# Reordering the prologue of a fused attention and expert layer: loads, statistics, casts and one fold

**Profiler page.** How to read it: one execution, slowest core, us unless ns; L and a number is a source line. 1 busy time by engine, 2 the same in 40 slices (tenths; PEclk the granted TensorE clock), 3 DMA queues, 4 the chain that set the end, 5 groups by cost and what they waited for, 6 DMA issues and landing times.

```text
span 919.6 us, 12631 instructions; the slowest of 8 cores (912.0 to 919.6 us)
## 1 busy us (share of the span) xinstructions
PE 885.1 (96%) x4345; PEld 393.0 (43%) x4345; DVE 431.1 (47%) x628; ACT 261.7 (28%) x396; POOL 272.8 (30%) x223
## 2 busy tenths in 40 slices
PE   3799899999999999999999999999999999999998
PEld 1344434444444444444444444444444444444433
DVE  1333633223321456726646654673664665451372
ACT  2577321331111531430521332133052142222100
POOL 2556510000000470453443246045244324500000
PEclk9799999999999999999999999999999999999998
DMA  8999928225443000021013013003001201101102
GB/s 256 302 343 339 320 97 128 56 46 92 92 110 120 1 1 1 24 109 53 1 69 115 1 46 138 1 24 125 36 1 69 114 2 48 45 1 46 46 0 92
DMA packets 13885, 80.72 MB, mean 88 GB/s; under 512 B 2816, under 2 KB 3456, under 8 KB 7680
## 3 DMA queue, kind: packets, MB, share of 16 engines
q1 hardware_dynamic: 12096, 68.87, 20.8%
q0 software_dynamic: 1728, 11.04, 7.1%
HBM read 74.17 MB, written 16.78 MB: 99 GB/s over the span
## 4 chain that ended last, share of the span: by engine, by line
PE 94%; DVE 3%; DMA 2%; issue 1%; ACT 1%; SPq 0%; DVEq 0%; ACTq 0%
PE pb L512 24%; PE pb L476 24%; PE pb L381 19%; PE pb L535 13%; PE pb L335 5%; DMA wqf<-wqkvT 2%; PE pb L326 2%; PE pb L492 1%; PE pb L486 1%; PE pb L321 1%; DVE rqk L660 1%; PE pb L542 1%; PE pb L527 1%; PE pb L520 0%; DVE wqc L614 0%
## 5 line engine op out<-in xcount | busy, mean ns | idle before, releaser
L956 ACT ACTIVATE hsb<-pb,r1bS 128x512 bf16<-128x512 f32 x128 | 87.8, 687 | 217.6 <-PE pb L476 217.5
L535 PE MATMUL pb<-P,UO 128*128 128x512 bf16 x512 | 123.1, 386 | 0.0
L476 PE MATMUL pb<-yn,AhF 128*128 128x512 bf16 x512 | 120.3, 379 | 1.4 <-DVE R1Tb L655 1.1
L512 PE MATMUL pb<-yn,R1Tb 128*128 128x512 bf16 x512 | 120.9, 379 | 0.2 <-DVE P L754 0.2
L512 PE MATMUL pb<-yn,AvFI 128*128 128x512 bf16 x512 | 121.0, 379 | 0.0
L476 PE MATMUL pb<-yn,AhI 128*128 128x512 bf16 x512 | 120.5, 379 | 0.0
L804 DVE TENSOR_TENSOR ybuf<-ybuf,pb 128x512 f32<-128x512 f32 x64 | 43.9, 685 | 139.2 <-PE pb L535 139.2
L737 DVE TENSOR_TENSOR_SCAN cumS<-onesCol,carry,pb 128x512 f32<-128x512 f32 x56 | 71.7, 1280 | 58.0 <-PE pb L512 58.0
L1111 POOL TENSOR_TENSOR yn<-ybuf,accM 128x512 bf16<-128x512 f32 x56 | 68.9, 1272 | 79.4 <-ACT accM L975 73.1
L1115 POOL TENSOR_TENSOR yn<-yn,ssb 128x512 bf16<-128x512 bf16 x56 | 63.0, 1162 | 45.5 <-ACT ssb L943 45.5
L476 PEld LDWEIGHTS pb<-yn,AhI 128*128 128x128 bf16 x512 | 49.9, 98 | 60.4 <-issue 0.5
(11 more groups left out here) (178 smaller groups left out, 918.7 us busy)
## 6 DMA issues: line engine op xcount, KB each, us to landing
ybuf<-xT SPq DMA_DIRECT2D x8, 2048.0 KB, 8.2
outT<-ybuf SPq DMA_DIRECT2D x32, 512.0 KB, 2.6
AvFI<-xT SPq DMA_DIRECT2D x8, 1024.0 KB, 13.8
AhF<-xT SPq DMA_DIRECT2D x4, 1024.0 KB, 18.0
AhI<-xT SPq DMA_DIRECT2D x4, 1024.0 KB, 21.1
AvFI<-R1T SPq DMA_DIRECT2D x4, 1024.0 KB, 12.4
AhF<-U SPq DMA_DIRECT2D x2, 1024.0 KB, 16.3
AhI<-U SPq DMA_DIRECT2D x2, 1024.0 KB, 18.6
```

The costliest lines, as they stand in the source:

```text
L476: i = e.matmul(bank[n % 2], w[:, c * D + jc * 128:c * D + (jc + 1) * 128], rch(yn[s % 2], c), start=(c == 0), stop=(c == NCH - 1))
L512: i = e.matmul(bank[k], w[:, c * KR + (kc % 4) * 128:c * KR + (kc % 4 + 1) * 128], rch(yn[s % 2], c), start=(c == 0), stop=(c == NCH - 1))
L535: i = e.matmul(bank[k], UO[:, kc * D + dc * 128:kc * D + (dc + 1) * 128], rch(P2, kc), start=False, stop=(kc == NCH - 1))
L956: e.activation(hsb[n % 6], bank[n % 2], AF.Gelu, bias=r1bS[:, k % 8:k % 8 + 1]).then_inc(S["gelu"], 1)
```

**Timings so far.**

| what | value |
|---|---|
| time, median of 3 runs | 923.56 us (921.84 to 1005.74) |
| the profiled execution's own time | 921.1 us |
| its span on the slowest core (5) | 919.6 us (cores: 912.0 to 919.6) |
| TensorE busy (PE) | 885.1 us, 96% |
| VectorE (DVE) / ScalarE (ACT) / GpSimd (POOL) busy | 431.1 / 261.7 / 272.8 us |
| PE busy from 0 to 20, 20 to 30, 30 to 40 us | 6.23 / 4.48 / 9.20 us |
| PE busy from 40 to 100, 100 to 120 us | 60.00 / 14.81 us |
| granted clock of PE at 20 to 30, 30 to 40, 40 to 60 us | 0.80 / 0.69 / 1.00 |

**Reference program.**

```python
# linear attention over channels, heads of 16 channels
xn  = rms_norm(ln(x)) * norm_weight
q, k, v = split(xn @ w_qkv.T)                  # 3 x 128 channels
A   = softmax(l2(q) * exp(temperature) @ l2(k).T)   # 16 x 16 per head, over all tokens
x   = x + (A @ v) @ w_out.T
# expert layer, two branches
y   = ln(x)
Q, K = y @ W_Q.T, y @ W_K.T
def branch(Q, K, V, W, U, b):
    prod = (Q @ V) * cumsum(K @ W, over tokens)         # 8 experts x 64
    wt   = softmax(gelu(Q @ router_w1.T + b1) @ router_w2.T + b2 + expert_bias)
    return ((prod * wt) @ U + wt @ b) / token_number
out = branch(Q, K, V_fwd, W_fwd, ...) + alpha * branch(Q @ W_inv.T, K @ W_inv.T, W_inv_exp, V_inv, ...)
x   = x + out @ W_O.T
```

**Patch.** The query weights are loaded first, in two halves, and x tile 0 after them. VectorE scales the first half and ScalarE the second; their column mean and the centring come ahead of the first tile's statistics. Statistics are formed one tile ahead in place of two. In the staging ring U and the first half of W_O alternate with x tiles 2 to 7. The load of `woutT`, which waits for the last query product, stands behind the casts of R1T and WQ. The fold `vF` moves from before M to between M and `hI`, which uses M; the loads of WINT and Vf swap, as do those of WIN and Wiy. The wait for all folds before the third stage is split.

```diff
-FOLD = {"UO": 0, "hF": 16, "vF": 32, "M": 40, "hI": 56, "vI": 72, "C": 80, "BF": 88, "BI": 96, "end": 104}
+FOLD = {"UO": 0, "hF": 16, "M": 32, "vF": 48, "hI": 56, "vI": 72, "C": 80, "BF": 88, "BI": 96, "end": 104}
+BETWEEN = [None, None, ("U", 0), ("U", 1), ("U", 2), ("U", 3), ("WOT", 0), ("WOT", 1)]
...
         e.wait_ge(S["consts"], 1)
-        a_stats(0)
-        e.wait_ge(S["wq_g"], NCH)
         for c in range(NCH):
-            i = e.matmul(bank[4][:, 0:384], invd, wqc[:, c * 384:(c + 1) * 384], start=(c == 0),
+            e.wait_ge(S["wq_gv" if c < 4 else "wq_ga"], c % 4 + 1)
+            i = e.matmul(bank[7][:, 0:384], invd, wqc[:, c * 384:(c + 1) * 384], start=(c == 0),
                          stop=(c == NCH - 1))
         i.then_inc(S["wq_mean"], 1)
-        a_stats(1)
-        e.wait_ge(S["wq_c"], NCH)
-        e.wait_ge(S["ld_identb"], 16)
+        a_stats(0)
         for t in range(NT):
             a_qkv(t)
             if t >= 1:
                 a_gram(t - 1)
-            if t + 2 < NT:
-                a_stats(t + 2)
+            if t + 1 < NT:
+                a_stats(t + 1)
+            if t == 0:
+                e.wait_ge(S["ld_identb"], 16)
             a_transpose(t)
...
-        e.wait_ge(S["ld_Vf"], 16)
-        fold_narrow("vF", WQb, Vfb)
         e.wait_ge(S["ld_WINT"], 16)
-        fold_wide("M", 0, 8, WINTb, WQb)
+        fold_wide("M", 0, 16, WINTb, WQb)
         e.wait_ge(S["cast"], NCH)
         column_sums(6, negid, yn[0], S["negm"])
         e.wait_ge(S["sq"], NCH)
         column_sums(7, invd, ysq0, S["msq"])
-        fold_wide("M", 8, 16, WINTb, WQb)
-        e.wait_ge(S["fold_a"], FOLD["hI"] // 2)
-        e.wait_ge(S["fold_v"], FOLD["hI"] // 2)
+        e.wait_ge(S["ld_Vf"], 16)
+        fold_narrow("vF", WQb, Vfb)
+        e.wait_ge(S["fold_a"], FOLD["vF"] // 2)
+        e.wait_ge(S["fold_v"], FOLD["vF"] // 2)
         fold_wide("hI", 0, 16, Mb, R1Tb)
...
-        e.wait_ge(S["fold_a"], FOLD["end"] // 2)
-        e.wait_ge(S["fold_v"], FOLD["end"] // 2)
         for s in range(NT):
...
             for jc in range(NCH):
+                if s == 0 and jc < 2:
+                    e.wait_ge(S["fold_a" if jc == 0 else "fold_v"], FOLD["end"] // 2 - 1)
                 h_group(s, 0, jc)
+                if s == 0 and jc == 1:
+                    e.wait_ge(S["fold_a"], FOLD["end"] // 2)
+                    e.wait_ge(S["fold_v"], FOLD["end"] // 2)
...
-        e.wait_ge(S["ld_wqkv"], 16)
         e.wait_ge(S["ld_gamma"], 16)
-        for c in range(NCH):
+        e.wait_ge(S["ld_wqkv0"], 16)
+        for c in range(4):
             e.tensor_scalar_mul(rch(wqc, c, 384), rch(wqf, c, 384),
-                                gammaS[:, c:c + 1]).then_inc(S["wq_g"], 1)
+                                gammaS[:, c:c + 1]).then_inc(S["wq_gv"], 1)
+        e.wait_ge(S["ld_wqkv1"], 16)
         e.wait_ge(S["wq_mean"], 1)
...
         e.wait_ge(S["consts"], 1)
-        a_sq(0)
+        e.wait_ge(S["ld_gamma"], 16)
         e.wait_ge(S["ld_temp"], 16)
         e.activation(ethS, tempS, AF.Exp).then_inc(S["eth"], 1)
+        e.wait_ge(S["ld_wqkv1"], 16)
+        for c in range(4, NCH):
+            e.activation(rch(wqc, c, 384), rch(wqf, c, 384), AF.Copy,
+                         scale=gammaS[:, c:c + 1]).then_inc(S["wq_ga"], 1)
+        a_sq(0)
         a_mean_square(0)
         a_scale(0)
         a_sq(1)
         for t in range(NT):
             if t + 1 < NT:
                 a_mean_square(t + 1)
+                a_scale(t + 1)
             if t + 2 < NT:
                 a_sq(t + 2)
-            if t + 1 < NT:
-                a_scale(t + 1)
             a_norms(t)
...
-        x_load(0)
-        e.dma_start(out=wqf, in_=dw["wqkvT"]).then_inc(S["ld_wqkv"], 16)
-        x_load(1)
-        x_load(2)
+        for h in range(2):
+            e.dma_start(out=wqf[:, h * 1536:(h + 1) * 1536],
+                        in_=dw["wqkvT"][:, h * 1536:(h + 1) * 1536]).then_inc(S[f"ld_wqkv{h}"], 16)
+        for t in range(3):
+            x_load(t)
+        weight_load(*BETWEEN[2])
...
-        for t in range(3, 7):
+        for t in range(3, NT):
             x_load(t)
-            weight_load("U", t - 3)
-        x_load(7)
-        for q in range(4):
+            weight_load(*BETWEEN[t])
+        for q in range(2, 4):
             weight_load("WOT", q)
...
-        e.wait_ge(S["a_qkv"], 3 * NT)
-        load(woutb, "woutT", "ld_wout")
         for q in range(2):
             weight_cast(R1Tb, "R1T", q)
         e.wait_ge(S["wq_c"], NCH)
...
         for q in range(2, 4):
             weight_cast(R1Tb, "R1T", q)
+        e.wait_ge(S["a_qkv"], 3 * NT)
+        load(woutb, "woutT", "ld_wout")
         e.wait_ge(S["t_bO"], 1)
+        load(WINTb, "WINT", "ld_WINT")
         load(Vfb, "Vf", "ld_Vf")
-        load(WINTb, "WINT", "ld_WINT")
```

More of the change, by code:

```diff
@@ L109, in _pieces @@
         order += [("x", t, 0), ("x", t, 1)]
-        if 3 <= t < 7:
-            order.append(("U", t - 3))
-    order += [("WOT", q) for q in range(4)]
+        order += [p for p in (BETWEEN[t],) if p]
+    order += [("WOT", q) for q in range(2, 4)]
     order += [("R1T", q) for q in range(2)]
@@ L289, in build_program @@
     names = (
-        "ld_wqkv", "ld_gamma", "ld_temp", "ld_mask", "ld_identf", "ld_r1b", "ld_r2b", "ld_eb",
+        "ld_wqkv0", "ld_wqkv1", "ld_gamma", "ld_temp", "ld_mask", "ld_identf", "ld_r1b", "ld_r2b", "ld_eb",
         "ld_alpha", "ld_alpha16", "ld_nvinv", "ld_identb", "ld_wout", "ld_R2", "ld_sel", "ld_Esel", "ld_bT",
@@ L293, in build_program @@
         "ld_WK", "ld_Wf", "st_in0", "st_in1", "st_in2", "st_in3", "st_in4", "st_in5", "st_cast", "y_in0", "y_in1", "y_in2", "out_st",
-        "consts", "wq_g", "wq_mean", "wq_c", "a_negm", "a_msq", "a_sq", "a_m2", "a_var", "a_ln", "a_s",
+        "consts", "wq_gv", "wq_ga", "wq_mean", "wq_c", "a_negm", "a_msq", "a_sq", "a_m2", "a_var", "a_ln", "a_s",
         "a_qkv", "a_ev", "a_tr", "a_trs", "a_gram", "a_nsq",
@@ L334, in a_qkv @@
                 for c in range(NCH):
+                    if g == 0:
+                        e.wait_ge(S["wq_c"], c + 1)
                     i = e.matmul(bank[4 + g % 2], wqc[:, c * 384 + oc * 128:c * 384 + (oc + 1) * 128],
@@ L614, in vector_program @@
             e.scalar_tensor_tensor(rch(wqc, c, 384), rch(wqf, c, 384), gammaS[:, c:c + 1],
-                                   bank[4][:, 0:384], ALU.mult,
+                                   bank[7][:, 0:384], ALU.mult,
                                    ALU.subtract).then_inc(S["wq_c"], 1)
@@ L845, in fold_dst @@
         for name, dst, wide in (("BI", BI, False), ("BF", BF, False), ("C", Cb, False),
-                                ("vI", AvI, False), ("hI", AhI, True), ("M", Mb, True),
-                                ("vF", AvF, False), ("hF", AhF, True), ("UO", UO, True)):
+                                ("vI", AvI, False), ("hI", AhI, True), ("vF", AvF, False),
+                                ("M", Mb, True), ("hF", AhF, True), ("UO", UO, True)):
             if g >= FOLD[name]:
@@ L1065, in gpsimd_program @@
         load(Eselb, "Esel", "ld_Esel")
-        for t in range(3, 7):
+        weight_cast(Ub, "U", 0)
+        for t in range(3, NT):
             x_cast(t)
-            weight_cast(Ub, "U", t - 3)
-        x_cast(7)
-        for q in range(4):
+            name, q = BETWEEN[t]
+            weight_cast(Ub if name == "U" else WOTb, name, q)
+        for q in range(2, 4):
             weight_cast(WOTb, "WOT", q)
-        e.wait_ge(S["a_qkv"], 3 * NT)
-        load(woutb, "woutT", "ld_wout")
         for q in range(2):
@@ L1080, in gpsimd_program @@
             weight_cast(R1Tb, "R1T", q)
+        e.wait_ge(S["a_qkv"], 3 * NT)
+        load(woutb, "woutT", "ld_wout")
         e.wait_ge(S["t_bO"], 1)
+        load(WINTb, "WINT", "ld_WINT")
         load(Vfb, "Vf", "ld_Vf")
-        load(WINTb, "WINT", "ld_WINT")
         load(Vixb, "Vix", "ld_Vix")
-        e.wait_ge(S["fold_mm"], FOLD["M"])
+        e.wait_ge(S["fold_mm"], FOLD["vF"])
+        load(WINb, "WIN", "ld_WIN")
+        e.wait_ge(S["fold_mm"], FOLD["hI"])
         load(Wiyb, "Wiy", "ld_Wiy")
-        e.wait_ge(S["fold_mm"], FOLD["hI"])
-        load(WINb, "WIN", "ld_WIN")
         load(WKb, "WK", "ld_WK")
```

**After the run.** New time over old: 0.9834, so faster.

The kernel after takes 905.82 us (median of 4 runs), the kernel before beside it 922.7 us. The medians differ by 16.9 us. One run of each kernel (1005.74 us before, 1086.4 us after) was a slow one, and the ratio is that of the fast runs: 0.9834 with a 95% interval of 0.9808 to 0.986, so 1.7% faster. In the profiled execution the slowest core's span falls from 919.6 to 903.7 us, and the cores lie closer together: 912.0 to 919.6 us before, 899.8 to 903.7 us after.

The account below looks back on a forecast made before the run. The prediction took TensorE, busy 96% of the span, to bound the kernel. Its terms, 6 + 4 + 1.5 = 11.5 us, taken from 923.56 us gave 912 us, with 904.5 to 919 us as the range.

Parts of the forecast that it names:

- The start: Before the first query product: it comes at 25 us, 9.5 us earlier; second tile's statistics give 3.5 back, net 6 us.
- UO's folds: Between the stages: TensorE's 4.2 us wait for UO's eviction shrinks once the held load stands behind GpSimd's casts, 4 us gained.
- The later folds: V_f's fold fills M's 1.0 us eviction wait; the looser third-stage wait saves part of 1.1 us; together 1.5 us.
- What was feared: At the x tiles: each of eight waits 2 us for load or scale, 16 us, ending at 928 us; 3% slower by over 2%.

**Why the prediction was right in its range and short in its sum.**

The main cause of the measured gain is the order of TensorE's work at the start. With the column mean of the query weights ahead of the first statistics, and the second tile's statistics behind the first query product, that product starts at 24.06 us in place of 34.05 us (medians of the eight cores), and the first stage ends 6.8 us earlier. (The statistics are the mean and mean square of an x tile; centring takes the column mean away from the query weights.) The early end then also removes the pile of casts that held VectorE in the folds of U and W_O. With this start put alone into the kernel before, the time fell by 10.0 us, from 918.27 to 908.24 us; the whole change without its moved load brought 12.5 us there, to 905.79 us. The remaining 2.4 us lie at the later folds. The kernel after takes 905.6 to 905.8 us wherever it was run, but the kernel before took 918.27, 921.6 and 922.7 us in the three sets, so the size of the gain moves by 4.4 us with the set.

The predicted 912 us stood with a range of 904.5 to 919 us; the measured 905.82 us lies in it, near its lower end. The prediction summed 11.5 us, and the medians differ by 16.9 us. The three stretches it priced gave 15.2 us on the latest core. Of the rest, 0.7 us lie in the third stage, which the change leaves alone, and 1.0 us between the profiled executions (15.9 us) and the medians: these 1.7 us are luck.

- **The start, 6 us foreseen, 6.8 us measured.** The size was right: the first product was put at 25 us and came at 24.06 us (24.92 us on the latest core), and the 3.45 us of statistics are given back, nearly in full, since the stage from the first product to UO's first fold (U with W_O) grew from 69.3 to 72.5 us. The reason given was half wrong. The prediction had the first product follow the first tile's second half, with the weights landed early. With the first tile loaded ahead of the weights again, the kernel took 904.94 us beside the 905.59 us of the kernel after, so the early weights are not what carries it. What carries it are two things together. Statistics one ahead alone, in the kernel before, left TensorE waiting 4.7 us for the centring; the first product came at 26.81 us, but the 24 products behind that wait took 6.9 to 8.3 us by core, against 5.5 to 5.7 us in the kernel after, and the first stage ended only 1.8 us earlier. The early mean with statistics two ahead again cost 5.1 us of the gain. The scaling of the weights on two engines, which comes with the early mean, was not run apart.
- **UO's folds, 4 us foreseen, 6.0 us on the latest core.** The term was mis-sized in one way and credited wrongly in another. The prediction priced the wait of 4.2 us alone. Behind that wait the products also ran slower, which cost 1.85 us more on the slowest core (below); by the medians of the cores the gain here is 4.65 us. And it named the load of `woutT`, which holds GpSimd until the last query product, as the one thing to move. Moving that load alone did gain 4.2 us in the old kernel, but with the load put back in the new one the time stayed at 905.79 us, and the folds of U and W_O took the same 28.3 us as in the kernel after (medians). When the first stage ends earlier, less has landed behind the hold: GpSimd stood idle 2.81 us in place of 10 us, and two casts ran back to back in place of six.
- **The later folds, 1.5 us foreseen, 2.4 us measured.** V_f's fold does fill the wait of 1.0 us for M, and the split wait saves all of the 1.1 us at the third stage, where the prediction counted a part: neither wait is left in the trace after the change. Together they gave 0.3 us more than the two waits.
- **What was feared.** Lost slack with statistics one ahead, and U and W_O between x tiles, were to make each tile wait 2 us on the way to 928 us. No such wait appeared: on the slowest core TensorE was busy 20.00 of 20.00 us in each of the stretches from 40 to 60 and 60 to 80 us of the kernel after. With U and W_O in their old places and the new start, the folds began at the same 96.6 us, so the new order of the ring neither helps nor hurts the first stage.

That the wait for UO costs more than its length is seen on the kernel before, core 1 against core 2, by the chains of these cores (start us, us, what). First core 1:

```profile
104.53 10.73 DVE rqk L660
...
115.80 0.70 DVE UO L655
116.50 0.14 issue
116.64 3.21 PE pb L381 x8
```

And core 2:

```profile
105.04 7.05 DVE rqk L660
...
113.95 0.69 DVE UO L655
114.64 0.14 issue
114.78 1.89 PE pb L381 x8
```

On core 1 TensorE had waited 4.6 us and its next eight products took 3.21 us; on core 2 it had waited 2.2 us and they took 1.89 us. On the four cores that waited 4.0 to 4.6 us the granted clock was 0.96 from 100 to 140 us, on the four that waited 2.1 to 2.6 us it was 1.00. Against the 28.34 us that the stretch from UO's first fold to the bias products takes without a wait, the first four lost their wait and 1.85 us more, the others their wait and 0.17 us. The four slowest cores were of the first kind, and the time is that of the slowest. The length of the wait does not settle it alone: with the statistics one ahead alone, one core waited 2.09 us, had a clock of 0.96 and lost 1.85 us as well, while core 7 of the kernel before waited the same 2.09 us and lost 0.17 us.

**What to carry to other kernels.**

Where two results are needed before the main products can start, put the one with the longer tail on other engines first on TensorE, and let TensorE work on the other during that tail: here the 4.3 us of centring ran under the first tile's statistics. Against the order that left the centring bare, the first product came 1.5 us earlier and the first stage ended 3.9 us earlier, as the products behind it met no pause: from 20 to 30 us the granted clock was 1.00 on all cores, against 0.70 to 0.86. Work for a later tile that stands ahead of the first main product is paid for at the start, even when it is only moved and not added. Before a cast or load is moved to remove a pile-up, ask whether the pile comes from the hold or from what lies before it arriving late: either cure sufficed here, and in the folds behind the pile the two together gained no more than the earlier start with the load left in its place.

**What the hardware showed.**

- VectorE's maximum over 128 x 2 numbers lasted 7.05, 8.89 or 10.73 us by core in the kernel before, in steps of 1.84 us, which is the time from one cast of GpSimd to the next, and on every core it ended within 0.05 us of the end of a cast. It ran 0.17 us where GpSimd was idle. The Trainium skill, page "SBUF — State Buffer", section "SBUF: two separate sides", says that VectorE in some forms and GpSimd take a shared port pair as an exclusive lock, whole instruction by whole instruction. The trace agrees on the blocking, and shows more: the waiting instruction mostly did not come in between casts that followed each other without a gap, and sat through up to six of them. On seven of the eight cores it ended with the last cast ahead of a gap, if only one of 0.02 us; on core 7 the next cast came 1.84 us after the one before it, with no gap, and the maximum ended all the same.
- The same stretch of TensorE cost more or less by the wait before it: the first 24 query products took 8.30 us after the wait of 4.7 us for the centring and 5.30 us where the statistics ran straight into them. From 20 to 30 and from 30 to 40 us the granted clock was 0.82 and 0.84 in the first case, and 1.00 in both stretches of the kernel after. A granted clock of 1.00 is the upper of TensorE's two levels (2.4 GHz); a value between is a stretch spent partly at the lower one (1.2 GHz).
- The last tile has such a loss on some cores, on three of the eight before and on seven after. In the kernel after, the granted clock was 0.69 from 880 to 890 us on the slowest core, whose third stage lasted 620.9 us, and 1.00 on the core that finished first, with 617.0 us. These 3.9 us are a spread of the end; what decides which core has it, and whether the change has a part in it, was not tested.
